# Gated cross-attention and a two-of-eight expert layer: the router on rows before their normalisation, and a new order of the engines' work up to the experts

### What does this kernel compute?

```python
x = x + tanh(g_xattn[0]) * xattn(layernorm(x), ctx_2048)     # x [4, 512, 512], ctx [4, 512, 512], f32
x = x + tanh(g_ffn[0])   * moe(layernorm(x), Wg, w1, w2)

def xattn(x, weight):     # both rounded to fp8 steps by blocks, then multiplied in f32
    xq = quant_dequant_act_1x128(x)
    wq = quant_dequant_weight_128x128(weight)
    return einsum('emk,enk->emn', xq, wq)

def moe(x, Wg, w1, w2):   # Wg [512, 8], w1 [8, 512, 2048], w2 [8, 2048, 512]
    xr = x.reshape(2048, 512)
    probs = softmax(xr @ Wg)
    gate_vals, expert_idx = top_k(probs, 2)
    # each expert takes its first C = 640 rows, in the order of the rows; later ones are dropped
    h = relu(einsum('ecd,edf->ecf', dispatched, w1))
    expert_out = einsum('ecf,efd->ecd', h, w2)
    # each row is the sum of its two experts' outputs, weighted by gate_vals
```

### Which lines change?

The router's weights are freed of their column mean on the chip (`sum_router`, `even_router`: `wg_even` is `wg` minus the mean over its 512 rows), so the mean of a row drops out of its product. `turn_norm` turns the rows as `residual` left them, and the logits are multiplied with the row's reciprocal deviation when VectorE takes them out of PSUM (`take_logits`, in place of ScalarE's `keep_logits`). The normalised rows are still made for `x_split`. Two semaphores become one for each batch. The first product of an expert waits for the high and low quarters of its weights one by one, ScalarE and VectorE make the first expert's quarters at other places, and 22 matmuls without use (`keep_busy`) stand between the products that find the first rows. The orders of the four engines up to the experts are laid out anew.

```diff
@@ TensorE
+            def bank_read(i, ready):
+                if i >= 2:
+                    pe.wait_ge(ready[(i - 2) // MT], (i - 2) % MT + 1)
+            def sum_router():
+                pe.wait_ge(q["const_base"], 1)
+                pe.wait_ge(q["consts_in"], 48)
+                for k in range(KD):
+                    mm = pe.matmul(wg_sums, ones32, wg_sb[:, k, :], start=(k == 0), stop=(k == KD - 1))
+                mm.then_inc(q["wg_summed"], 1)
             def turn_norm(b, ms=range(MT)):
                 for m in ms:
                     i = b * MT + m
-                    pe.wait_ge(q["xn_ready"], i + 1)
+                    pe.wait_ge(q["prod_read"], i + 1)
...
-                        mm = pe.transpose(turn_ns[m % 2][:, k, :], xn[:, m, k * P:(k + 1) * P], ident32[:, :])
+                        mm = pe.transpose(turn_ns[m % 2][:, k, :], x_all[:, i, k * P:(k + 1) * P], ident32[:, :])
             def router(b, ms=range(MT)):
...
-                        mm = pe.matmul(logits_of(g)[:, i, :], xnT[:, m, k, :], wg_sb[:, k, :],
+                        mm = pe.matmul(logits_of(g)[:, i, :], xnT[:, m, k, :], wg_even[:, k, :],
...
             find_rows(0, 6)
+            keep_busy(8)
             place(2)
+            keep_busy(2)
+            keep_busy(3)
             find_rows(6, 8)
             find_rows(8, 12)
             find_rows(12, 16)
+            keep_busy(4)
+            keep_busy(5)
             find_gates()
...
             def expert(e, last):
-                pe.wait_ge(q["w1_lo"], e * KD + KD)
...
                         for wh, xh in PASSES:
+                            if f == 0 and wh + xh == 0:
+                                pe.wait_ge(q["w1_hi"], e * KD + k + 1)
+                            if f == 0 and wh == 1:
+                                pe.wait_ge(q["w1_lo"], e * KD + k + 1)
@@ ScalarE: the end of the order
+            split_w1(0, 0)
+            split_w1(0, 1)
             normalise(2, [0])
             normalise(2, [1])
+            copy_norm(2, [2])
+            copy_norm(2, [3])
+            split_w1(0, 2)
+            copy_turned(3, [2])
+            copy_turned(3, [3])
+            split_w1(0, 3)
...
+            copy_norm(3, [2])
+            copy_norm(3, [3])
             normalise(3, [0])
             normalise(3, [1])
             normalise(3, [2])
             normalise(3, [3])
...
             halve(3, 0)
             halve(3, 1)
-            keep_logits(2)
             exponents()
-            split_w1(0, 2)
-            split_w1(0, 3)
@@ VectorE
+            def even_router():
+                dve.wait_ge(q["wg_summed"], 1)
+                V.scalar_tensor_tensor(wg_even[:, :, :], wg_sums.unsqueeze(1).broadcast_to([P, KD, E]), -1.0 / D,
+                                       wg_sb[:, :, :], ALU.mult, ALU.add).then_inc(q["wg_ready"], 1)
+            def take_logits(g):
+                tiles = slice(*GROUPS[g])
+                dve.wait_ge(q["logits_done"], GROUPS[g][1])
+                V.tensor_tensor(logits[:, tiles, :], logits_of(g)[:, tiles, :], over(rstd_b[:, tiles], E),
+                                ALU.mult).then_inc(q["logits_read"], 1)
+                dve.wait_ge(q["logits_read"], g + 1)
...
             residual(3, [0])
-            norm_scale(2)
-            first_norm(1)
+            low_w1(0, 0)
             first_scale(1)
             residual(3, [1])
+            choose(0)
+            take_logits(1)
+            choose(1)
+            first_places(0)
             residual(3, [2])
             norm_var(3)
-            norm_scale(3)
             residual(3, [3])
             norm_var(4)
+            norm_scale(3)
+            first_places(1)
             norm_scale(4)
-            choose(0)
-            choose(1)
-            first_places(0)
             first_onehots(0, 6)
+            take_logits(2)
+            choose(2)
             first_onehots(6, 8)
             low_rows(3, 0)
-            low_rows(3, 1)
-            first_places(1)
-            choose(2)
             first_onehots(8, 12)
             first_places(2)
+            low_rows(3, 1)
             powers()
             first_onehots(12, 16)
             places()
+            list_loads()
             gates()
             first_rows()
-            low_w1(0, 0)
+            first_gates()
             low_w1(0, 1)
-            first_gates()
-            notes_of_rows()
             low_w1(0, 2)
             low_w1(0, 3)
-            list_loads()
+            notes_of_rows()
```

More of the change, by code:

```diff
@@ L301, in build @@
         xq_ready = [sem(f"xq_ready{b}") for b in range(B)]
+        xqT_ready = [sem(f"xqT_ready{b}") for b in range(B)]
+        xnT_ready = [sem(f"xnT_ready{b}") for b in range(B)]
         c_upped = [sem(f"c_upped{b}") for b in range(B)]
@@ L645, in _ @@
             attend(0, [3])
[L646 to L647 removed]
             sums(0)
[L649 to L650 removed]
             turn_x(1, [3])
[L652 to L656, removed]
             turn_norm(0, [0])
             turn_norm(0, [1])
+            turn_norm(0, [2])
+            turn_tops(3)
+            turn_norm(0, [3])
+            attend(1, [0])
@@ L659, in _ @@
+            attend(1, [1])
+            spread_tops(3)
+            attend(1, [2])
             attend(1, [3])
-            turn_norm(0, [2])
-            turn_norm(0, [3])
             router(0, [0])
[L663 to L669, removed]
             turn_norm(1, [0])
             turn_norm(1, [1])
-            attend(2, [3])
+            turn_x(2, [0])
@@ L673, in _ @@
+            turn_x(2, [1])
+            router(0, [1])
+            router(0, [2])
             router(0, [3])
             router(1, [0])
-            router(1, [1])
-            turn_x(3, [0])
-            turn_x(3, [1])
             turn_norm(1, [2])
             turn_norm(1, [3])
+            turn_x(2, [2])
+            router(1, [1])
+            attend(2, [0])
+            attend(2, [1])
+            turn_norm(2, [0])
+            router(1, [2])
+            turn_norm(2, [1])
+            router(1, [3])
@@ L680, in _ @@
+            turn_x(2, [3])
+            turn_x(3, [0])
+            attend(2, [2])
+            attend(2, [3])
+            router(2, [0])
+            sums(1)
+            turn_x(3, [1])
             attend(3, [0])
+            turn_norm(2, [2])
+            router(2, [1])
+            turn_norm(2, [3])
             attend(3, [1])
+            router(2, [2])
             turn_x(3, [2])
             turn_x(3, [3])
[L684 to L696, removed]
             turn_norm(3, [0])
             turn_norm(3, [1])
+            router(2, [3])
+            attend(3, [2])
+            place(0)
+            attend(3, [3])
+            place(1)
+            router(3, [0])
             turn_norm(3, [2])
@@ L987, in _ @@
             row_mag(0, 0)
+            centre(1)
             up(0, 1)
+            down(0, [0])
+            up(1, 0)
             row_mag(0, 1)
-            down(0, [0])
+            row_mag(1, 0)
+            context_mag(0)
+            up(1, 1)
             down(0, [1])
-            centre(1)
-            context_mag(0)
-            context_mag(1)
             down(0, [2])
-            up(1, 0)
+            row_mag(1, 1)
             copy_turned(0, [0])
+            down(0, [3])
+            down(1, [0])
@@ L998, in _ @@
+            down(1, [1])
             copy_turned(0, [1])
             copy_turned(0, [2])
-            down(0, [3])
-            row_mag(1, 0)
+            copy_turned(0, [3])
             centre(2)
+            down(1, [2])
             square(0, 0)
-            down(1, [0])
-            up(1, 1)
+            copy_turned(1, [0])
+            copy_turned(1, [1])
+            context_mag(1)
+            down(1, [3])
+            copy_turned(1, [2])
+            square(0, 1)
+            square(0, 2)
@@ L1035, in _ @@
+            norm_root(0)
+            copy_norm(0, [3])
             up(3, 0)
+            up(3, 1)
+            row_mag(3, 0)
+            copy_turned(2, [0])
+            copy_norm(1, [0])
             down(2, [2])
+            copy_norm(1, [1])
+            copy_turned(2, [1])
             down(2, [3])
-            norm_root(0)
-            halve(0, 0)
-            row_mag(3, 0)
-            copy_turned(2, [2])
[L1042 to L1049, removed]
+            context_mag(3)
+            square(1, 0)
+            row_mag(3, 1)
+            copy_norm(1, [2])
+            copy_norm(1, [3])
+            halve(0, 1)
+            root(1)
+            square(1, 1)
+            down(3, [0])
+            square(1, 2)
+            copy_turned(2, [2])
+            copy_norm(2, [0])
+            copy_norm(2, [1])
+            copy_turned(2, [3])
@@ L1258, in residual, with copy_turned, copy_norm @@
                 prep.step(last)
+            def even_router():
[8 more added lines that the diff above has]
+                dve.wait_ge(q["logits_read"], g + 1)
+            def copy_turned(b, ms):
+                for m in ms:
```

(33 more changed lines are left out.)

142 lines of the change are left out of this document (55 added, 87 removed).

### What does the profiler show before the change?

The page is one execution under the profiler, slowest core; times in us unless marked ns, Lnnn a source line. Parts: engine busy times, 40 slices in busy tenths (PEclk is TensorE's granted clock), DMA queues, the critical chain, the costliest instruction groups (busy, mean ns, idle before and its releaser), DMA issues.

```text
span 884.4 us, 12028 instructions
## 1 busy us (share of the span) xinstructions
PE 809.7 (92%) x4249; PEld 386.8 (44%) x4250; DVE 607.7 (69%) x991; ACT 365.3 (41%) x587; POOL 236.6 (27%) x208
## 2 busy tenths in 40 slices
PE   0287989499999999999999999999999999999995
PEld 0133558344444444444444444444444444444442
DVE  5999868957495777678678567856785677565430
ACT  3798996434133441444043404340434143414310
POOL 2133331477333023303321222023202320232010
PEclk9999997589999999999999999999999999999998
DMA  8600634395576366427542554256427542502000
GB/s 297 275 0 1 223 127 155 128 229 134 143 187 208 115 154 225 131 95 189 211 154 101 125 226 154 97 129 226 151 98 130 227 141 109 130 32 64 1 25 24
DMA packets 79033, 123.16 MB, mean 139 GB/s; under 512 B 43134, under 2 KB 43150, under 8 KB 74912
## 3 DMA queue, kind: packets, MB, share of 16 engines
q1 hardware_dynamic: 68032, 93.33, 33.3%
q0 software_dynamic: 10976, 29.50, 11.5%
HBM read 96.52 MB, written 18.95 MB: 131 GB/s over the span
## 4 chain that ended last, share of the span: by engine, by line
PE 74%; DVE 11%; issue 4%; POOL 4%; ACT 4%; DMA 2%; POOLq 0%; DVEq 0%; ACTq 0%
PE mm L762 36%; PE mm L829 33%; POOL lists L484 3%; PE mm L802 2%; ACT region L884 1%; PE mm L741 1%; DVE region L1193 1%; DVE region L1204 1%; DMA gains<-in_g_ffn 1%; DVE region L1235 1%; DVE region L1231 1%; DMA lists<-notes,goals 1%; PE mm L542 1%; PE mm L570 1%; POOL region L461 1%
## 5 line engine op out<-in xcount | busy, mean ns | idle before, releaser
L829 PE MATMUL mm<-region,w_split 128*128 128x512 f16 x1536 | 335.6, 381 | 2.0 <-DVE loads L1427 2.0
L762 PE MATMUL mm<-region 128*128 128x512 f16 x1536 | 335.8, 379 | 0.0
L829 PEld LDWEIGHTS mm<-region,w_split 128*128 128x128 f16 x1536 | 150.9, 98 | 185.3 <-issue 6.0
L762 PEld LDWEIGHTS mm<-region 128*128 128x128 f16 x1536 | 148.8, 98 | 181.3 <-issue 4.2
L1112 ACT ACTIVATE region<-mm 128x512 f16<-128x512 f32 x128 | 76.4, 597 | 310.7 <-PE mm L829 310.7
L1535 DVE SCALAR_TENSOR_TENSOR region<-mm,region 128x512 f16<-128x512 f32 x128 | 88.5, 691 | 108.4 <-ACT region L1112 108.4
L474 POOL DMA_INDIRECT out<-region,back_now x40 | 64.0, 1600 | 169.3 <-DVE region L1548 140.2
L1538 DVE SCALAR_TENSOR_TENSOR region<-w_stage,w_scale,region 128x512 f16<-128x512 f32 x128 | 96.1, 751 | 0.0
L1115 ACT ACTIVATE region<-w_stage,w_scale 128x512 f16<-128x512 f32 x128 | 91.2, 712 | 0.0
L451 POOL PARTITION_ALL_REDUCE peak_all<-peak x14 | 4.9, 346 | 282.2 <-DVE peak L1302 274.7
L1322 DVE TENSOR_REDUCE top<-w_stage 128x1 f32<-128x512 f32 x112 | 75.9, 678 | 0.6 <-DMA w_stage<-in_L_ffn_w 0.6
(11 more groups left out here) (196 smaller groups left out, 593.8 us busy)
## 6 DMA issues: line engine op xcount, KB each, us to landing
w_stage<-in_L_ffn_w SPq DMA_DIRECT2D x64, 1024.0 KB, 5.6
region<-in_x SPq DMA_DIRECT2D x4, 1024.0 KB, 13.5
x_split<-region SPq DMA_DIRECT2D x8, 512.0 KB, 3.9
out<-region SPq DMA_DIRECT2D x4, 1024.0 KB, 7.4
w_stage<-in_ctx SPq DMA_DIRECT2D x2, 1024.0 KB, 12.9
region<-in_ctx SPq DMA_DIRECT2D x2, 1024.0 KB, 15.5
region<-x_split,row_next POOLq DMA_INDIRECT x40, 4.7
region<-out,row_next POOLq DMA_INDIRECT x40, 3.7
```

What stands on the lines that cost most here:

```text
L762: mm = pe.matmul(mm2[s % 2][:, :], hidden[:, hh, f, s * P:(s + 1) * P], w2_split[:, wh, f, :], start=(f == 0 and hh + wh == 0), stop=(f == ...
L829: mm = pe.matmul(products(f), w1_split[:, wh, k, f * P:(f + 1) * P], xT[:, xh * KD + k, 0:WIDE], start=(k == 0 and wh + xh == 0), stop=(k ...
```

### What were the times without the change?

| | before |
|---|---|
| median of 3 runs | 885.37 us |
| the profiled execution's own time | 886.08 us |
| its span in the trace | 884.4 us |
| TensorE (PE) busy | 809.7 us, 92% |
| VectorE (DVE) busy | 607.7 us, 69% |
| ScalarE (ACT) busy | 365.3 us, 41% |
| 100 to 120 us: busy PE, DVE, ACT | 18.38, 16.59, 20.00 us |
| 120 to 140 us: busy PE, DVE, ACT | 19.32, 10.63, 18.13 us |
| granted clock, 140 to 150, 150 to 180, 180 to 185, 185 to 190 us | 0.61, 0.50, 0.68, 1.00 |
| expert products, f16, 128x512 (two groups of 1,536) | 335.8 and 335.6 us busy |

### What happened to the run time?

The kernel now needs 0.63% more time.

The kernel after the change took 892.23 us (median of 9 runs, 888.98 to 893.04), beside 886.13 us for the kernel before on the same chip (10 runs, 884.91 to 887.82). The ratio is 1.0063 [1.0051, 1.0075]: 0.6% slower, where 875.5 us had been predicted.

What follows compares the result with a forecast made beforehand. The prediction took the start of the first expert product as setting the end; 9 (gather) + 1 (list loads) + 1.5 (clock) - 2 (weight quarters ahead) gave about 10 us off, so 875.5 us, range 868 to 882.

Steps and rivals of the forecast that it cites:

- The first product about 10 us earlier: Start of the first expert product on TensorE: the terms 9 + 1 + 1.5 - 2 were summed to about 10 us off.
- a gather 9 us earlier: First gather, at 164.41 before: 9 us of about 11 freed were counted, as split rows and VectorE's queue keep the rest.
- The saving of the router: Last residual to last choice, 16.7 us before: with the router on raw rows put at 5 us, freeing about 11.
- charged the whole new order with 2 us: Weight quarters ahead of the last products, 4 us of ScalarE and 2.3 us of VectorE: 2 us charged against the gain.
- Whatever brings that product forward comes off the time one for one, and nothing behind it is changed: From the first expert product on, TensorE is busy without a gap (89.47 of 90 us), so its start sets the end.
- List loads ahead of the gather, 1 us: Gather to first product: removes a 1.99 us wait for loads, about 1 us of it behind another floor; 1 us counted.
- Dummy matmuls, 1.5 us from the clock: First product, at half clock from 177.5 to about 183: may return 1 to 2 of 2.9 us; 1.5 counted.
- The way to slower that was named: Copies of turned tiles wait behind weight splits, last attention product over 14 us later, about 888 us; slower had chance 0.05.

### Why was the prediction wrong?

Predicted were 875.5 us, 10 us faster; measured were 892.23 us beside 886.13, a ratio of 1.0063 [1.0051, 1.0075].

**The main cause of the slower time.** What sets the end is not the first expert product alone. It is the later of two arms that meet when TensorE turns expert 1's remaining rows: 63 us of work behind the first product, and GpSimd's 32 list writes with all that waits behind them (the gathers of the sums, the `entries` transfer, the reduced peak, VectorE's maxima and its combine). In the kernel before the arms were level: the turn at 240.81 had waited 0.53 us. The new layout started the lists 8.8 us later (182.02, was 173.19). Their writes then ran 2.4 us shorter from first to last and the stages behind them 2.0 us shorter in all, so that the turn came 4.5 us later (245.28), after 3.94 us in which TensorE stood still. Behind that gap its granted clock was 0.69 for 5 us, and the part from the turn to the end took 1.3 us more. That is the span's 5.8 us. With only the making of the lists' contents moved ahead of two of the three weight quarters the lists started at 176.95 and the turn at 242.12, though the product moved by 0.7 us. With three repairs of the new layout together (the notes earlier, a mask later, wide matmuls where the clock had fallen), the product stood at 174 with all list writes and with half of them left out; by that cut alone the turn went from 240.14 to 236.84 and the time from a ratio of 0.9989 to 0.9931 [0.9914, 0.9947].

**How much of the miss that is.** The forecast was about 10 us faster and the result is 6.1 us slower, 16 us apart. Some 12 of them are the first product itself: it was to come about 10 us earlier and came 2.05 us later (179.55, was 177.50). Without the wait at the turn, TensorE would have been there at 241.3 us (245.28 less 3.94), 0.5 us later than in the kernel before: an estimate, by which the arm of the product alone leaves the time about where it was. So the lists account for the loss, and the late last residual, below, for the gain that never arose.

**Why the lists started later.** Two parts. The row numbers came 4.2 us later (167.60, was 163.37). And the last step of making the notes that the lists carry began 13.3 us behind them (at 180.90) and not 8.6 (at 171.93): the notes were put behind three splits of weight quarters, 6.88 us of VectorE from 171.36 on, where two had taken 4.60, and VectorE stood idle for 2.46 us ahead of the gates, a wait that two splits had covered before.

**Why the row numbers came later although the router was shortened.** From the last residual to the row numbers it took 18.4 us and not 25.0, 6.6 saved. But the last residual began at 149.21 and not at 138.38, 10.8 lost. Of these:
- 6.95 us: the last attention product ended at 145.29 (was 138.34). The granted clock was 0.74, 0.50 and 0.50 in the three stretches of 4 us from 96 to 108; it fell at 98, after 6 us of short f32 products and turns of the router that had been brought together, with TensorE busy 5.68 of the 6; before it was 1.00 in all three. With 14 wide f16 matmuls among them it stayed at 1.00; this brought the last residual to 146.96, 2.3 us earlier, and the time to a ratio of 1.0026 [1.0014, 1.0038]. TensorE then has no slack to make up a loss: busy 39.55 of 40 us from 100 to 140 (37.70 before). The order of the head, in which the first attention product comes 6.3 us later (55.93, was 49.65), may be a source of the rest; it was not tested, and stays open.
- 3.9 us, what is left of the 10.8: a mask of 128x32 elements on VectorE took 4.05 us under a subtraction of GpSimd, ahead of the last two residuals. Moved behind them, with a variance of 0.5 us, it brought the last residual to 144.37 and the row numbers to 162.83, and the time to a ratio of 1.0011 [0.9997, 1.0024].

With the notes, the mask and the filler mended together the kernel took 886.59 us, ratio 0.9989 [0.9973, 1.0005]: these three repairs give back the whole loss. The first product was then 3.5 us ahead of the kernel before, and still no gain stands clear of the noise, since the arm of the lists held the turn (240.14, a wait of 3.46 us).

**Step by step.** Two steps failed, the first two of this list.
- The first product about 10 us earlier, from a gather 9 us earlier: the gather came 4.2 us later (168.64, was 164.41) and the product 2.05 later. The saving of the router was nearly right in kind: 16.7 us from last residual to last choice became 7.1, against 5 counted. But the prediction held the last residual at its place, at 138.38, and charged the whole new order with 2 us, for weight quarters ahead of the last attention products. The last residual came 10.8 us later, and the third split ahead of the notes was not in the sum at all.
- "Whatever brings that product forward comes off the time one for one, and nothing behind it is changed": a second arm ended level with the product's. That TensorE was busy 89.47 of 90 us was true of a kernel whose two arms ended together, and does not say that the second would follow the first. The order of the calls behind the product was left as it was, but the start of the lists was not. The prediction looked at GpSimd's gather and not at its list writes, although these stood in the chain that ended last of the kernel before. With the product brought to 174.00, 3.5 us ahead of the kernel before, the turn came 0.7 us ahead and the ratio was 0.9989 [0.9973, 1.0005].
- The saving also did not come with the router's change by itself: alone, in the old orders of TensorE and VectorE, the kernel took 887.62 us, ratio 1.0008 [0.9995, 1.0022]; the row numbers stayed 25.05 us behind the last residual, since VectorE's own work fills that stretch.
- List loads ahead of the gather, 1 us: right in kind. The product's wait of 1.99 us for them is gone; from row numbers to product it takes 11.95 us and not 14.1, more than counted. No run tells the loads' part of it from the rest.
- Dummy matmuls, 1.5 us from the clock: the granted clock is 0.81 in 160 to 170 us, where it was 0.50, but 0.50 again from 170 to 180 and 0.67 from 180 to 185 (was 0.68), so that the first product began at half speed as before, and nothing came back. Another 1.3 us were lost behind the new gap ahead of 245.28.
- The way to slower that was named, a last attention product more than 14 us late and 888 us, did not occur: it was 7 us late. The kernel became slower with a product only 2.05 us later, by the arm that the prediction did not have.

**The hold between VectorE and GpSimd.** The trace shows it as 4.05 us for a mask that took 0.18 us once moved, beside GpSimd's subtraction from 142.60 to 146.68. The Trainium skill, page "SBUF — State Buffer", section "Who interferes with whom", says that the two engines share a pair of ports, that a VectorE instruction of the two-port modes (it names `tensor_scalar`) or with two inputs from SBUF contends for them, and that whoever issues first keeps them for its whole instruction. The traces agree: the mask waited until GpSimd's subtraction had ended, and a residual with its product from PSUM, beside the same subtraction in the run with the mask moved, took its usual 0.75 us.

### What carries over to other kernels?

A busy engine does not make its first instruction the one that sets the end: follow the chain that ended last through the whole stretch that is to be shifted, list the arms that meet it, and ask of every one whose slack is smaller than the gain hoped for whether the change brings its start forward too. Here an engine with 27% busy held the second arm, and an earlier product paid only once that arm was cut. When orders are laid out anew, look at the small operations of one engine that now fall under a long operation of the other, and price the first stage anew: a saving at its end is worth nothing if its end comes later.

### What did the runs show of the hardware?

- TensorE's granted clock fell from 2.4 to 1.2 GHz at 98 us, after 6 us in which the profile has it busy for 5.68 with short f32 products and turns, and stayed up with 14 wide f16 matmuls among them. The profile models the ends of matmuls, so this busy share is no measure of the work done; which property of the short ones counts was not tested. The Trainium skill, page "TensorE: Matmul & The Clock Gate", section "Part 1: The HAM clock gate", has the same two levels and puts the lower one down to idle time; here it came with only 0.32 us of idle time in those 6 us, and the measurement decides.
- A wait of TensorE can cost more than its length. Behind waits of 2.9, 3.9 and 4.4 us the granted clock fell (to 0.70, 0.69 and 0.58 in the 5 us windows there) and the rest of the kernel took 1.7, 1.3 and 2.8 us more than the usual 643.6; behind waits of 3.0 and 3.5 us in two other kernels the clock stayed at 1.00 and nothing was added. What decides between them stays open.
- An operation of three elements in a row can hold VectorE for 4.08 us: of the same instruction, begun 0.04 us ahead of GpSimd's it took 0.16 us, and begun 0.04 us behind it 4.08.
- Most of the small indirect DMAs cost GpSimd 1.29 us from start to start: in the kernel after it is 40.5 us from the first of the 32 list writes to the last, in the kernel before, whose first ones took longer, 42.9.
- `PARTITION_ALL_REDUCE` starts 7.1 to 8.7 us behind the later of `entries` and `peak` in the eleven traces (8.3 us in the kernel before, 7.8 after, 7.65 with half of the lists left out of the kernel before, where GpSimd had been idle for 26.68 us). The trace puts this down to no other engine; what it is stays open.
